# All stores of the output issued from GpSimd's DMA queue, with the loads left on SyncE's

### What is the reference?

```python
# x: (32, 64, 1024); ids: (32,), one of 8 experts for each sequence
base   = einsum('btd,od->bto', x, W)                 # W: 1024 x 1024
logits = einsum('btd,ed->bte', x, Wr) + 5.0 * one_hot(ids, 8)[:, None, :]
topw, topi = top_k(logits, 2)
gates  = sum(one_hot(topi, 8) * softmax(topw)[..., None], axis=-2)
h      = einsum('btd,erd->bter', x, A)               # 8 experts, rank 16
y      = base + 2.0 * einsum('bter,bte,eor->bto', h, gates, B)

h2     = einsum('bsd,nrd->nbsr', y, lora_A)
lora   = einsum('nbsr,nor->bso', h2, lora_B * (2.0 * lora_weights)[:, None, None])
return x + einsum('bsd,od->bso', y, ffn_W) + bias + lora
```

### Which lines change?

The 32 stores of the output are taken out of SyncE's program and put at the end of GpSimd's, in the order in which VectorE finishes the quarters. Each waits for the same semaphore and counts up the same one as before. SyncE's loads keep their order and their own waits, the one for the stores of a buffer's former pair among them, and SyncE still waits for all stores at the end.

```diff
 @block.sync
-            def store(q, n, made):
-                s, h = n // 10 - 1, n % 10 - 1
-                sp.wait_ge(c_done[n], made)
-                sp.dma_start(out[SUBS * q + s, :, halves[h]], x_nat[:, q % 2, s, halves[h]]).then_inc(stored[q % 2], 16)
...
             for q in range(-1, PAIRS):
-                if q >= 1:
-                    store(q - 1, 21, q)
                 if 0 <= q < PAIRS - 1:
                     if q >= 1:
                         sp.wait_ge(stored[(q + 1) % 2], 64 * ((q + 1) // 2))
                     load_nat(q + 1)
...
                     load_x("A12", q + 2)
-                if q >= 0:
-                    store(q, 22, q + 1)
-                    store(q, 11, q + 1)
                 if q + 2 < PAIRS and q + 2 > 0:
...
                     load_x("A22", q + 2)
-                if q >= 0:
-                    store(q, 12, q + 1)
-            store(PAIRS - 1, 21, PAIRS)
             for b in range(2):
                 sp.wait_ge(stored[b], 64 * PAIRS // 2)
...
 @block.gpsimd
+            def store(q, n):
+                s, h = n // 10 - 1, n % 10 - 1
+                pool.wait_ge(c_done[n], q + 1)
+                pool.dma_start(out[SUBS * q + s, :, halves[h]], x_nat[:, q % 2, s, halves[h]]).then_inc(stored[q % 2], 16)
+
+            for q in range(PAIRS):
+                for n in (22, 11, 12, 21):
+                    store(q, n)
```

### What did one profiled run look like?

How to read it: one execution, slowest core, us unless ns; L and a number is a source line. 1 busy time by engine, 2 the same in 40 slices (tenths; PEclk the granted TensorE clock), 3 DMA queues, 4 the chain that set the end, 5 groups by cost and what they waited for, 6 DMA issues and landing times.

```text
span 314.6 us, 4167 instructions
## 1 busy us (share of the span) xinstructions
PE 310.3 (99%) x1490; PEld 260.7 (83%) x1490; DVE 218.5 (69%) x471; ACT 109.7 (35%) x193; POOL 17.3 (6%) x15
## 2 busy tenths in 40 slices
PE   8999999999999999999999999999999999999995
PEld 7878888788888898888988988888888898898884
DVE  4869999998897889878268538718916835862531
ACT  4784857647354434233012203203202301320000
POOL 0147000031101000000000000000000000000000
PEclk9999999999999999999999999999999999999999
DMA  7956016012017343460532253064064143311011
GB/s 285 409 229 185 29 28 217 25 51 85 0 53 218 135 148 122 125 241 34 174 120 111 77 192 133 3 233 167 2 201 161 41 138 131 133 67 38 32 61 73
DMA packets 18390, 38.58 MB, mean 123 GB/s; under 512 B 3010, under 2 KB 4034, under 8 KB 18370
## 3 DMA queue, kind: packets, MB, share of 16 engines
q1 hardware_dynamic: 18368, 38.32, 35.0%
q10 hardware_dynamic: 2, 0.00, 0.0%
HBM read 29.93 MB, written 8.39 MB: 122 GB/s over the span
## 4 chain that ended last, share of the span: by engine, by line
PE 99%; DVE 0%; issue 0%
PE ps L1508 49%; PE ps L1370 26%; PE ps L1491 9%; PE ps L1519 2%; PE ps L1517 2%; PE ps L1518 2%; PE ps L1316 1%; PE ps L1310 1%; PE ps L1319 1%; PE ps L1438 1%; PE ps L1333 1%; PE ps L1341 1%; PE ps L1337 1%; PE ps L1528 1%; PE ps L1432 1%; DVE x_nat L1016 0%
## 5 line engine op out<-in xcount | busy, mean ns | idle before, releaser
L1016 DVE TENSOR_TENSOR x_nat<-ps,x_nat 128x512 f32<-128x512 f32 x56 | 38.6, 691 | 72.3 <-PE ps L1519 61.5
L1508 PE MATMUL ps<-diff,x_S 128*128 128x512 f32 x288 | 68.6, 393 | 0.0
L1508 PEld LDWEIGHTS ps<-diff,x_S 128*128 128x128 f32 x288 | 53.5, 188 | 11.0
L1508 PE MATMUL ps<-direct,x_A 128*128 128x512 f32 x192 | 44.8, 389 | 0.0
L1508 PEld LDWEIGHTS ps<-direct,x_A 128*128 128x128 f32 x192 | 36.0, 188 | 7.5
L615 ACT ACTIVATE x_S<-raw_S 128x512 fp32r<-128x512 f32 x32 | 19.2, 627 | 58.6 <-PE ps L1508 44.2
L1491 PEld LDWEIGHTS ps<-aw,raw_A 128*128 128x128 f32 x256 | 30.7, 190 | 0.5
L1491 PE MATMUL ps<-aw,raw_A 128*128 128x136 f32 x256 | 30.9, 279 | 0.0
L1370 PE MATMUL ps<-U_hi,diff 128*128 128x512 f32 x96 | 30.5, 389 | 0.0
L615 ACT ACTIVATE x_A<-raw_A 128x512 fp32r<-128x512 f32 x16 | 9.9, 628 | 42.2 <-PE ps L1508 42.2
L1508 PE MATMUL ps<-direct,x_S 128*128 128x512 f32 x96 | 23.7, 396 | 0.0
(11 more groups left out here) (169 smaller groups left out, 488.4 us busy)
## 6 DMA issues: line engine op xcount, KB each, us to landing
raw_A<-in_xt SPq DMA_DIRECT2D x32, 256.0 KB, 3.8
x_nat<-in_xn SPq DMA_DIRECT2D x16, 512.0 KB, 4.1
out_t<-x_nat SPq DMA_DIRECT2D x32, 256.0 KB, 2.1
f_raw<-in_ffn_w SPq DMA_DIRECT2D x8, 512.0 KB, 7.8
V_raw<-in_w_blocks SPq DMA_DIRECT2D x12, 256.0 KB, 3.5
raw<-in_w_blocks SPq DMA_DIRECT2D x5, 512.0 KB, 5.7
lora<-in_lora_ab SPq DMA_DIRECT2D x2, 512.0 KB, 4.1
X_raw<-in_w_blocks SPq DMA_DIRECT2D x4, 256.0 KB, 4.3
```

The lines of the kernel that those rows point to most:

```text
L1016: nc.vector.tensor_tensor(quarter, ps[:, 3 * (q % 2) + bank, :], quarter, add).then_inc(done, 1)
L1508: ins = nc.tensor.matmul(dst, x[:, i, c, :], right(RIGHT[name], c, j), start=(first and n == 0), stop=(n == 3 * KH - 1), skip_group_check= ...
```

### What were the times without the change?

| | before |
|---|---|
| time, median of 3 runs (lowest to highest) | 316.52 us (316.36 to 316.63) |
| the profiled execution: its own time | 316.43 us |
| its span, from the first to the last instruction | 314.6 us |
| TensorE matmul busy | 310.3 us (99%) |
| VectorE busy | 218.5 us (69%) |
| ScalarE busy | 109.7 us (35%) |
| GpSimd busy | 17.3 us (6%) |
| SyncE's DMA queue | 18368 packets, 38.32 MB, 35.0% of 16 engines |
| mean granted TensorE clock | 1.000 |

### What did the forecast say?

The prediction took TensorE to bound the kernel where the stores run. It summed 0 in the steady stage plus 1.3 us at the end: 316.5 + 1.3 = 317.8 us, range 316.7 to 319.3.

### What happened to the run time?

Slower: a run takes 0.53% more time than it did.

With all stores on GpSimd's queue the kernel takes 318.05 us (median of 5 runs, 317.68 to 318.27), against 316.41 us (316.17 to 316.63, 5 runs) for the kernel before: 1.6 us more, a ratio of 1.0053 with a 95% interval of 1.0041 to 1.0065. The profiled execution took 318.27 us, its span 316.4 us.

What follows compares the result with a forecast made beforehand.

Steps and rivals of the forecast that it cites:

- Steady stage worth nothing: In the stage where the stores run: TensorE bounds it, no store makes it wait, so moving the stores gives 0 us.
- The last store exposed: At the kernel's end: GpSimd issues the last store later than SyncE, costing 0.7 to 2.0 us, likeliest 1.3 us.
- The landing of the last store as the end of the span: At the kernel's end: the last store lands at about 314.3 us, which sets the end of the 314.6 us span.
- The strongest way to "not slower": At the last store: idle GpSimd issues it as fast as SyncE; time stays at 316.5 us; chance of the same 0.14.
- 3 us more for each store: On the other side: each store from GpSimd costs some 3 us more, and the end comes at 319.5 us.

### Why was the prediction right on the time, with a mis-sized term and a missed one?

**The main cause.** The kernel got 1.6 us slower (316.41 to 318.05) in its last five microseconds alone. Some 0.6 us come from the last store, which is issued and lands later from GpSimd. The other 1.1 us come from GpSimd's closing DRAIN, the instruction that ends its program: GpSimd had issued 32 DMAs, its DRAIN ended 1.35 us after the last of them had landed, and so the program could end only 1.56 us after SyncE's wait for the stores was released, where it was 0.45.

**Steady stage worth nothing: right.** The prediction read from the chain (99% TensorE) and from TensorE's waits that no store holds TensorE up, and from the timeline that the loads of `x_nat`, which wait for stores, have some 25 us of slack. With the first 28 stores on GpSimd and the last four on SyncE the kernel took 316.40 us, beside 316.32 for the kernel before, measured next to it: a ratio of 1.000 (0.999 to 1.001). In the changed kernel the `x_nat` load moved from 266.41 to 267.08 us and SyncE's waits for stores grew from 11.0 to 52.8 us; TensorE had no wait in that stage.

**The last store exposed: right, but its term was mis-sized.** The prediction gave the later issue from GpSimd 1.3 us, estimated between 0.7 and 2.0 as no trace had a price for it. It measured 0.56 us, under even the lower bound: GpSimd's issue starts 0.30 us after the end of the add where SyncE's started after 0.03 (+0.27), and from there to the release of SyncE's wait it is 2.34 us where it was 2.05 (+0.29). With only the last store on GpSimd the kernel took 317.01 us beside 316.37, +0.6 us. By the Trainium skill, "DMA: Bandwidth & Descriptors", section "Latency and other measured facts", the first byte takes about 0.6 us on the path of SyncE and ScalarE and about 1 us on GpSimd's. That difference of 0.4 us lies between the 0.29 us that this trace shows from the start of the issue and the 0.56 us from the end of the add; the first byte itself is measured in no run here. With GpSimd storing only 16 of the 128 rows and SyncE the rest the kernel took 316.97 us, so most of the delay doesn't come from the amount of data; in the traces it was 0.46 us with the 16 rows and 0.73 with the whole store as GpSimd's only one (2.53 and 2.80 us from the end of the add to SyncE's release, against 2.07 before). That 0.73 is above the 0.56 of the changed kernel as the first DMA of GpSimd's in an execution takes 0.69 us to issue and a later one 0.54.

**The landing of the last store as the end of the span: wrong, and the term that was missing.** The step "lands at about 314.3, which sets the end of the 314.6 us span" was carried over to the changed kernel, where it no longer holds. There the landing releases SyncE at 314.88 us, GpSimd's DRAIN goes on to 316.21, and the span ends at 316.44. This adds 1.12 us, for which the prediction had no term, and which is twice what the later store turned out to cost. A memset as GpSimd's last work cost nothing (316.39 us, DRAIN over 0.05 us behind it), so it takes DMAs. With one DMA from GpSimd the DRAIN ended 0.08 us after that DMA had landed, which is hidden, as SyncE's own way to the end takes 0.45 us from its release. With eight it ended 0.37 us after the landing of the last, with 28 1.19, with 32 1.35: 0.04 us more for each DMA issued in the whole run. A single DMA of 16 rows landed sooner than one of 128, and the DRAIN ended sooner with it, again 0.08 us behind. So the DRAIN's end follows the landing, but the landing isn't all of it: with GpSimd made to wait until all stores had landed, the DRAIN still took 2.68 us from there and the kernel 319.86 us. With 28 DMAs but the last of them 20 us ahead of the end, it was over long before the end and cost nothing.

**The sum.** 0 + 1.3 gave 317.8 us, and the measured sum is 0 + 0.56 + 1.12 = 1.68 us by the traces, 1.64 by the times. The direction was right (slower, given a chance of 0.83; the interval of the ratio, 1.0041 to 1.0065, lies above 1), but that the time came within 0.3 us was luck: a term twice too large stood in for one that was missing. The strongest way to "not slower", GpSimd issuing as fast as SyncE, did not happen, by those 0.56 us; nor did 3 us more for each store, as all of GpSimd's stores landed within 2.3 to 3.4 us from the start of their issue.

**What stays open.** With the last store alone back on SyncE the kernel took 316.98 us, 0.6 more than the kernel before, though its GpSimd DRAIN was over 1.6 us ahead of the landing. The profiled execution was at 316.35 us and its end looked as before, so no trace shows where the slower ones lost it. As 28 stores on GpSimd cost nothing, what is left are the three stores of the last pair that stood beside SyncE's, the DRAIN running while the last pair was finished, or something that differs between any two programs; none of these was tried. In the changed kernel the parts at the end add up to the whole loss (1.68 us by the traces, 1.64 by the times) without it. What GpSimd does in its DRAIN for each DMA, and in the 2.68 us when nothing is outstanding, is not shown either, only its time.

### What carries over to other kernels?

Moving DMAs between queues is worth what it is worth at the exposed places, here the last store; waits of SyncE's queue that grow from 11 to 53 us can be free. Ask of every engine what it must still do after its last instruction: GpSimd without a DMA of its own was through its DRAIN in 0.05 us, and SyncE, which issued all the stores of the kernel before, in 0.01, while GpSimd with 32 DMAs behind it needed 3.1. So in a kernel like this keep the last stores on SyncE (four of them; with only the very last there 0.6 us stayed) and let GpSimd's last DMA start well ahead of the end: 28 of 32 stores on GpSimd were free that way. And don't let GpSimd wait at the end for its own stores, which put the whole DRAIN behind them and cost 1.8 us more (319.86 against 318.05 us).

### What did the runs show of the hardware that was not expected?

- GpSimd's closing DRAIN after DMAs of its own: it ended 0.08 us after the landing of the last with one, 1.35 us with 32, 0.041 us for each more, and took 2.68 us even when all 32 had landed before it began. SyncE's, at the end of the kernel before, took 0.01 us. The DRAIN has no row of busy time, and the chain that ended last stops ahead of its end.
- GpSimd's last DMA instruction started 0.30 us after the end of the add that released it, SyncE's 0.03 us.
- GpSimd's DMA instruction takes 0.54 us in the trace (the first of an execution 0.69), SyncE's 0.33 to 0.43. By the Trainium skill, "Perfetto Trace Analysis", section "DMA Instruction — SWDGE (GPSIMD)", the end of such a row is the end of the descriptor generation and not of the transfer; the trace agrees in that the row of 0.54 us ends well before the landing at 2.3 us from its start.
- The same 8.39 MB of output were 18368 - 13760 = 4608 packets from SyncE's queue (144 a store) and 2560 from GpSimd's (80 a store), at nearly the same share of the DMA engines' time (35.0 - 27.0 = 8.0% and 7.2%).
